# A quotient with an exponential seed, one factor and the gate on GpSimd, and divisions in the gaps of the rows

### Which function is being tuned?

```python
ek = exp(minimum(k, 30)); ekv = ek * v
num = scan_fwd(ekv) + scan_bwd(ekv) - ekv + exp(minimum(u + k, 30)) * v
den = scan_fwd(ek) + scan_bwd(ek) - ek + exp(minimum(u + k, 30))
cond(r) = sigmoid(r) * (num / maximum(den, 1e-8)) * (0.8 + 0.2 * tf)

# block 0: FFN with 4-bit weights, RMS norm
h = silu(base @ w_gate.T) * (base @ w_up.T)      # base = cond0(x), inner width 1408
y = h @ w_down.T
x = x + y / sqrt(mean(y * y) + 1e-6)
# block 1: layer norm of cond1(x), one of 64 tiles chosen per row by signs,
# 8 entries of the row mapped by a spline in the range of the tile's rows, added to x
x = x + spline_ffn(layernorm(cond1(x)))
```

### Which lines change?

The reciprocal's seed becomes an exponential of the denominator's bits, and the two factors get new constants. One factor, now without an added constant, is multiplied into the numerator by GpSimd (`factored`), which also multiplies the gate, raised by one on ScalarE, into the numerator for l = 0. VectorE keeps one operation for each step (`divide`). In the rows, the squares are taken at the start of a row, the division and the low halves of the input stand before the mix. In the last batch the steps stand at other pairs, and in the tail the turning of the ranges stands between the table look-ups.

```diff
-LAST_SCAN_AT = (-1, 2, 5, 8)
-LAST_WEIGH_AT = (0, 3, 6, 9)
-LAST_DIVIDE_AT = (1, 4, 7, 10)
+LAST_SCAN_AT = (-1, 2, 5, 7)
+LAST_WEIGH_AT = (0, 3, 6, 8)
+LAST_DIVIDE_AT = (2, 5, 8, 10)
...
+SEED_SCALE = -float(np.log(2.0)) / 2.0 ** 23
+SEED_BIAS = 127.0 * float(np.log(2.0)) - float(np.log(1.0307378))
+LEAD, ROOT, NEAR, REST_SQ = 0.32685756, 2.65032281, 0.88099305, 1.10915772
+SQUARES = ((float(np.sqrt(LEAD)), float(-np.sqrt(LEAD) * ROOT)), (1.0, -NEAR))
...
+                b, m, l = steps[k]
+                if l == 0:
+                    g.wait_ge(s["numerator_summed"], k + 1)
+                    g.wait_ge(s["gate_raised"], based_at[(b, m)] + 1)
+                    g.tensor_tensor(G[:, i, 1, :], G[:, i, 1, :], xTb[:, m, :], ALU.mult).then_inc(s["numerator_gated"], 1)
                 g.wait_ge(s["seed_ready"], k + 1)
                 g.tensor_tensor(EU[:, i, :], G[:, i, 0, :], F[:, i, 0, :], ALU.mult).then_inc(s["denominator_seeded"], 1)
-                g.wait_ge(s["numerator_summed"], k + 1)
+                if l == 0:
+                    g.wait_ge(s["numerator_gated"], based_at[(b, m)] + 1)
+                else:
+                    g.wait_ge(s["numerator_summed"], k + 1)
                 g.tensor_tensor(G[:, i, 1, :], G[:, i, 1, :], F[:, i, 0, :], ALU.mult).then_inc(s["numerator_seeded"], 1)
+
+            def factored(k):
+
+                i = k % 2
+                g.wait_ge(s["numerator_seeded"], k + 1)
+                g.wait_ge(s["factor_squared"], 2 * k + 1)
+                g.tensor_tensor(G[:, i, 1, :], G[:, i, 1, :], F[:, i, 0, :], ALU.mult).then_inc(s["numerator_factored"], 1)
...
-            def rows(t, first=True, second=True, cap=None, weigh=None):
+            def rows(t, first=True, second=True, cap=None, weigh=None, divide=None):
 
                 c, c1 = t % TC, (t - 1) % TC
                 if second:
                     g.wait_ge(s["variance_ready"], t)
                     g.tensor_tensor(stat[:, RSTD, c1:c1 + 1], stat[:, VAREPS, c1:c1 + 1], half[:, :], ALU.pow).then_inc(s["variance_root"], 1)
+                if divide is not None:
+                    factored(divide)
                 if first:
                     g.wait_ge(s["y_mean_square"], t + 1)
...
             def mix(b, i):
                 _, weigh, _, cap = mixing(b, i)
-                if cap is not None and i < PAIRS:
-                    exponentials(shares[cap])
                 if weigh is not None:
                     seeded(weigh)
 
+            def mix_first(b, i):
+                cap = mixing(b, i)[3]
+                if cap is not None:
+                    exponentials(shares[cap])
+
             def iteration(b, last):
+                mix_first(b, -1)
                 mix(b, -1)
                 for j in range(PAIRS):
                     e = PAIRS * b + j
                     if b > 0 and j == SELECT_AT:
                         select_slice(b - 1)
+                    if mixing(b, j)[2] is not None:
+                        factored(mixing(b, j)[2])
                     g.wait_ge(s["hidden_high"], e + 1)
                     g.tensor_tensor(h_lo[:, j, :], Tg[:, j % 2, :], h_hi[:, j, :], ALU.subtract).then_inc(s["hidden_low"], 1)
                     if b > 0 and j == 0:
                         rows(TC * b, first=False)
+                    mix_first(b, j)
                     if b == 0:
                         for i in unpack_with(j):
                             low_product(i)
                     mix(b, j)
                 for c in range(TC):
-                    rows(TC * b + c, second=c > 0, cap=mixing(b, PAIRS + c)[3], weigh=mixing(b, PAIRS + c)[1])
+                    rows(TC * b + c, second=c > 0, cap=mixing(b, PAIRS + c)[3], weigh=mixing(b, PAIRS + c)[1],
+                         divide=mixing(b, PAIRS + c)[2])
...
             def seed(k):
                 i = k % 2
                 a.wait_ge(s["denominator_floored"], k + 1)
-                a.activation(F[:, i, 0, :].bitcast(i32), G[:, i, 0, :].bitcast(i32), ACT.Copy, scale=-1.0, bias=SEED).then_inc(s["seed_ready"], 1)
+                a.activation(F[:, i, 0, :], G[:, i, 0, :].bitcast(i32), ACT.Exp, scale=SEED_SCALE, bias=SEED_BIAS).then_inc(s["seed_ready"], 1)
 
             def squares(k):
 
                 i = k % 2
                 a.wait_ge(s["numerator_seeded"], k + 1)
-                if k >= 1 and steps[k - 1][2] == 0:
-                    a.wait_ge(s["input_ready"], based_at[steps[k - 1][:2]] + 1)
-                elif k >= 1:
+                if k >= 1:
                     a.wait_ge(s["quotient_ready"], k)
-                for (sl, tt, _), dst in zip(factors, (work_ps, F[:, i, 0, :])):
-                    a.activation(dst, EU[:, i, :], ACT.Square, scale=-sl, bias=sl + tt).then_inc(s["factor_squared"], 1)
+                for (scale, bias), dst in zip(SQUARES, (F[:, i, 0, :], work_ps)):
+                    a.activation(dst, EU[:, i, :], ACT.Square, scale=scale, bias=bias).then_inc(s["factor_squared"], 1)
 
             def tanh_x(b, m):
                 if m == 0:
                     a.wait_ge(s["channels_loaded"], 16 * (b + 1))
                 a.activation(xTb[:, m, :], xTb[:, m, :], ACT.Tanh, scale=0.5).then_inc(s["gate_tanh_ready"], 1)
+                a.wait_ge(s["gate_tanh_ready"], based_at[(b, m)] + 1)
+                a.activation(xTb[:, m, :], xTb[:, m, :], ACT.Identity, bias=1.0).then_inc(s["gate_raised"], 1)
...
+                if first and mixes[2] is not None:
+                    squares(mixes[2])
                 if first:
                     a.wait_ge(s["y_ready"], t + 1)
...
-                    if mixes[2] is not None:
-                        squares(mixes[2])
                     a.wait_ge(s["mixed_ready"], t + 1)
...
-                if weigh is not None and steps[weigh][2] == 0:
-                    tanh_x(*steps[weigh][:2])
+                if scan is not None and steps[scan][2] == 0:
+                    tanh_x(*steps[scan][:2])
...
             look_up(range(4))
             turn_chosen(B - 1)
-            look_up(range(4, 8))
+            look_up(range(4, 5))
             pe.wait_ge(s["ranges_updated"], B)
             for i in range(2):
                 nc.tensor.transpose(ps[0:TILES, 3, P * i:P * (i + 1)], run[:, i, :], ident[:, :]).then_inc(s["ranges_turned"], 1)
+            look_up(range(5, 6))
             pe.wait_ge(s["ranges_in_parts"], 3)
+            pe.wait_ge(s["chosen_copied"], B)
             for c in range(NCH):
                 last = nc.tensor.matmul(ps[:, Y0 + 1, 12 * c:12 * (c + 1)], ohT[:, c * P:(c + 1) * P],
                                         look_part[:, :, :].rearrange("p a b -> p (a b)"), start=True, stop=True)
             last.then_inc(s["range_looked_up"], 1)
+            look_up(range(6, 8))
...
-            def first_factor(k):
-
-                if k is not None:
-                    i = k % 2
-                    v.wait_ge(s["numerator_seeded"], k + 1)
-                    v.wait_ge(s["factor_squared"], 2 * k + 1)
-                    nc.vector.scalar_tensor_tensor(work_ps, work_ps, factors[0][2], G[:, i, 1, :],
-                                                   ALU.add, ALU.mult).then_inc(s["first_factor_applied"], 1)
-
-            def second_factor(k):
+            def divide(k):
 
                 if k is not None:
                     b, m, l = steps[k]
                     i = k % 2
-                    v.wait_ge(s["first_factor_applied"], k + 1)
+                    v.wait_ge(s["numerator_factored"], k + 1)
                     v.wait_ge(s["factor_squared"], 2 * k + 2)
                     if l == 1 and b > 0:
                         v.wait_ge(s["quotient_turned"], TC * b)
-                    nc.vector.scalar_tensor_tensor(q1[:, m, :] if l else work_ps, F[:, i, 0, :], factors[1][2],
-                                                   work_ps, ALU.add, ALU.mult).then_inc(s["quotient_ready"], 1)
-
-            def gate_input(k):
-
-                if k is not None and steps[k][2] == 0:
-                    b, m, _ = steps[k]
-                    v.wait_ge(s["quotient_ready"], k + 1)
-                    v.wait_ge(s["gate_tanh_ready"], based_at[(b, m)] + 1)
-                    nc.vector.scalar_tensor_tensor(xTb[:, m, :], xTb[:, m, :], 1.0, work_ps, ALU.add, ALU.mult).then_inc(s["input_ready"], 1)
+                    nc.vector.scalar_tensor_tensor(q1[:, m, :] if l else xTb[:, m, :], work_ps, REST_SQ,
+                                                   G[:, i, 1, :], ALU.add, ALU.mult).then_inc(s["quotient_ready"], 1)
 
             def weigh_and_divide(w, r):
 
 
                 add_own(w)
-                first_factor(r)
+                divide(r)
                 floor_under(w)
-                second_factor(r)
-                gate_input(r)
-
-            def divide(k):
-                first_factor(k)
-                second_factor(k)
-                gate_input(k)
...
                 if not first:
-                    first_factor(r)
```

(31 more changed lines are left out.)

### What does the profiler show before the change?

How to read it: one execution, slowest core, us unless ns; L and a number is a source line. 1 busy time by engine, 2 the same in 40 slices (tenths; PEclk the granted TensorE clock), 3 DMA queues, 4 the chain that set the end, 5 groups by cost and what they waited for, 6 DMA issues and landing times.

```text
span 614.9 us, 6121 instructions
## 1 busy us (share of the span) xinstructions
PE 409.6 (67%) x1866; PEld 183.8 (30%) x1878; DVE 506.5 (82%) x712; ACT 326.5 (53%) x628; POOL 364.2 (59%) x299
## 2 busy tenths in 40 slices
PE   0000156767779678879957896998678789997800
PEld 0000022323234234333423342434233334453500
DVE  3999858999998788999977889998867776676587
ACT  2654525455556667445477663646865433357505
POOL 2474777777775636847547377645664364435136
PEclk9999997898899789989998999899798889998555
DMA  7400020000051020000100200000000000040004
GB/s 256 182 18 17 1 86 2 16 18 17 18 202 56 1 86 17 19 17 19 34 17 1 85 19 17 28 24 19 19 0 18 18 0 1 3 174 0 1 1 104
DMA packets 14513, 25.06 MB, mean 41 GB/s; under 512 B 3152, under 2 KB 3344, under 8 KB 14480
## 3 DMA queue, kind: packets, MB, share of 16 engines
q1 hardware_dynamic: 13040, 24.62, 11.4%
q0 software_dynamic: 1440, 0.04, 0.7%
HBM read 20.42 MB, written 4.24 MB: 40 GB/s over the span
## 4 chain that ended last, share of the span: by engine, by line
DVE 43%; issue 21%; POOL 12%; ACT 10%; PE 8%; POOLq 0%; DVEq 0%; ACTq 0%
DVE F L1034 10%; DVE G L1041 6%; DVE F L1050 3%; DVE ps L1058 3%; DVE G L1066 3%; DVE Tg L1268 2%; DVE Tg L1264 2%; POOL EU L428 2%; POOL G L430 2%; POOL G L426 2%; PE ps L885 2%; DVE ps L1086 1%; DVE wg_lo L1010 1%; ACT Tg L770 1%; PE ps L940 1%
## 5 line engine op out<-in xcount | busy, mean ns | idle before, releaser
L835 PE MATMUL ps<-base_hi,wg_hi 128*128 128x512 f16 x352 | 142.8, 406 | 87.9 <-DVE Tg L1264 50.2
L836 PE MATMUL ps<-base_lo,wg_hi 128*128 128x512 f16 x352 | 142.7, 406 | 0.0
L837 PE MATMUL ps<-base_hi,wg_lo 128*128 128x512 f16 x352 | 142.1, 404 | 0.0
L532 POOL TENSOR_TENSOR h_lo<-Tg,h_hi 128x512 f16<-128x512 f32 x44 | 52.0, 1182 | 112.2 <-ACT h_hi L788 112.0
L788 ACT ACTIVATE h_hi<-Tg 128x512 f16<-128x512 f32 x44 | 27.6, 628 | 117.8 <-DVE Tg L1268 117.8
L938 PE MATMUL ps<-wd_hi,h_hi 128*128 128x512 f16 x176 | 69.4, 394 | 26.3 <-DVE xf L1188 21.2
L1041 DVE TENSOR_TENSOR_SCAN G<-ps,F 128x512 f32<-128x512 f32 x64 | 78.9, 1275 | 1.1
L835 PEld LDWEIGHTS ps<-base_hi,wg_hi 128*128 128x128 f16 x352 | 36.2, 103 | 144.8 <-DVE Tg L1264 61.5
L419 POOL TENSOR_TENSOR ekv<-E,vs 128x512 f32<-128x512 f32 x32 | 40.7, 1270 | 52.8 <-ACT E L582 34.3
L940 PE MATMUL ps<-wd_hi,h_lo 128*128 128x512 f16 x176 | 69.0, 392 | 0.6
L939 PE MATMUL ps<-wd_lo,h_hi 128*128 128x512 bf16 x164 | 64.5, 393 | 0.0
(11 more groups left out here) (169 smaller groups left out, 887.9 us busy)
## 6 DMA issues: line engine op xcount, KB each, us to landing
kbuf<-in_kT SPq DMA_DIRECT2D x32, 256.0 KB, 3.1
xTb<-in_xT SPq DMA_DIRECT2D x4, 1024.0 KB, 5.1
z<-in_x SPq DMA_DIRECT2D x4, 1024.0 KB, 9.4
out<-z SPq DMA_DIRECT2D x16, 256.0 KB, 2.6
h_lo<-in_gu_pack SPq DMA_DIRECT2D x1, 704.0 KB, 6.6
xf<-in_gu_scale SPq DMA_DIRECT2D x1, 704.0 KB, 7.8
z<-in_dn_pack SPq DMA_DIRECT2D x1, 640.0 KB, 11.4
h_hi<-in_dn_scale SPq DMA_DIRECT2D x1, 640.0 KB, 11.9
```

The lines of the kernel that those rows point to most:

```text
L532: g.tensor_tensor(h_lo[:, j, :], Tg[:, j % 2, :], h_hi[:, j, :], ALU.subtract).then_inc(s["hidden_low"], 1)
L835: nc.tensor.matmul(dst, wg_hi[:, m, cols], base_hi[:, m, :], start=(m == 0), stop=False)
L836: nc.tensor.matmul(dst, wg_hi[:, m, cols], base_lo[:, m, :], start=False, stop=False)
L837: return nc.tensor.matmul(dst, wg_lo[:, m, cols], base_hi[:, m, :], start=False, stop=(m == CT - 1))
```

### How fast was the old version?

| what | before |
|---|---|
| time, median of 3 runs | 617.07 us (617.06 to 617.1) |
| the profiled execution's own time | 616.68 us |
| its span | 614.9 us |
| VectorE (DVE) busy | 506.5 us (82%) |
| TensorE (PE) busy | 409.6 us (67%) |
| GpSimd (POOL) busy | 364.2 us (59%) |
| ScalarE (ACT) busy | 326.5 us (53%) |
| chain that ended last, by engine | DVE 43%, issue 21%, POOL 12%, ACT 10%, PE 8% |

### What was predicted before the run?

VectorE was taken to set the pace in the hidden stages. Hidden stages -11, rows 0, prologue +2 and tail -3 sum to -12 us, giving 605 us, with a range of 594 to 614 us.

### Did it help?

New time over old: 1.002, so close to no change.

The kernel became slightly slower: 618.14 us (median of 20 runs) against 617.09 us before, a ratio of 1.002 with a 95% interval of 1.0013 to 1.0027. The profiled executions have spans of 615.9 us and 614.9 us.

The account below looks back on a forecast made before the run.

Parts of the forecast that it names:

- the hidden stages: Hidden stages of batches 0 to 2: VectorE is the limit, six removed operations per batch save 12 us, counted as 11.
- The prologue: Before the first silu: GpSimd gets eight more products ahead of the input's low half, partly in idle time: 2 us lost.
- The rows: Row stages: the saved 4 us and the division put into the tanh wait about pay for GpSimd's later root: 0.
- The tail: Kernel's end: ranges turned before the last table look-ups recover about 3 of 4.6 us that VectorE waits for TensorE.
- The way to the other side: GpSimd's longer queue limits rows (4 us lost per batch) and prologue (10 us): about 625 us; chance of slower 0.14.

### Why was the prediction wrong?

**The main cause.** All that the change took away or reordered was worth 22.7 us, and the 48 products that GpSimd took over for it cost 23.7 us. With those products left out (and with them the factor and the gate) the kernel took 594.47 us, against 617.1 us before and 618.14 us with them. They keep GpSimd busy for 62.6 us (424.9 against 362.3 us), and over a third of that stood on the path: 6.9 us in the prologue, 9.6 in the rows of batches 0 to 2, 5.1 in the hidden stages of these batches and 2.4 in that of batch 3 (the tail is 0.2 us shorter with them).

**The step that failed: the hidden stages (forecast -11 us, measured +1.4).** This term makes up 12.4 of the 13 us between forecast and outcome; the misses of the other terms nearly cancel. A hidden stage runs here from a batch's first silu to its last hidden product. The prediction took VectorE's 27.5 busy us in 30 as proof that each removed operation shortens these stages by its length, and put the cost of GpSimd's products in them at nothing. In a pair with a division, ScalarE runs five operations from the hidden product to the next silu, and the gate's tanh is the last; VectorE already waited 0.59 us for it, right behind the operation that the change removed. Without it VectorE waited 1.18 us. Six removed operations per batch were counted here; two of them stand behind the last hidden product, so four of 0.69 us, 2.8 us of VectorE, fall in each stage. Even with GpSimd's products left out the stages of batches 1 and 2 became only 0.5 us shorter each, and VectorE still waited 1.18 us in such a pair. That of batch 0 became 2.7 us shorter. So of 8.3 us removed 3.7 came back, and the products on GpSimd took 5.1 us from the same stages. With only the tanh moved ahead of the step's other work in ScalarE's queue the kernel before went from 617.23 to 605.4 us, with every VectorE operation still in it: the gain that was sought in fewer operations lay in the order on another engine.

**What then still kept the removed operations from paying.** With the tanh first in both kernels, where this wait is gone, the changed one takes 610.3 us and the one before 605.4. The hidden stages of batches 1 and 2 are then equally long in both (129.5 and 129.6 us together), that of batch 0 is 5.6 us longer in the changed kernel. A VectorE operation on SBUF alone takes longer beside GpSimd: the cap of the side input (its minimum with 30), 32 instructions that did not change, took 16.1 us before the change and 26.0 us after it. So of the 33 us of removed operations VectorE got 22.6 us of busy time back; with the products on GpSimd left out it got 33.6 (472.9 us busy, against 506.5 before). In the hidden stage of batch 1, with the tanh first, the caps took 4.98 in place of 3.14 us, and VectorE's busy time fell only from 62.60 to 62.04 us. No run kept the products on GpSimd and took this stretching away, so its share of each stage is read from the traces. The Trainium skill ("SBUF — State Buffer", section "Who interferes with whom") states that a VectorE instruction in a two-port mode, or one with two SBUF inputs against a GpSimd instruction that reads SBUF, contends for a shared port pair: the one that was issued first holds it and the other is blocked until it has finished. A VectorE instruction with at most one SBUF input outside those modes does not contend. The trace agrees: with both inputs in SBUF a product that started 0.5 us after a GpSimd instruction of 3.53 us took 3.56 us, and with one input in PSUM, at the same place, 0.69 us.

**The prologue (forecast +2 us, measured +5.4).** The mechanism was right and the term too small: I took part of the eight products to lie in GpSimd's idle time. With these eight done by VectorE again, on operands in PSUM, the first silu came at 93.7 us, not 97.6 (before: 92.2). Where the remaining 1.5 us come from stays open.

**The rows (forecast 0, measured +0.7 us for three batches).** Right in the sum: the prediction set a relief of VectorE against GpSimd's longer queue. Without the products the rows took 8.9 us less than before; the products gave back 9.6 us. The path was only in part the one given, that the root of the mean square stands behind a gate product and a factor. With the root taken ahead of the factor the kernel took 618.59 us, no less. VectorE's wait for the root rose from 18.3 to 40.9 us, and with the products left out it was still 32.1 us, so most of the rise is not theirs. The change also moved the division's squares on ScalarE ahead of the row's own, where they wait for GpSimd (3.31 us in the third row of batch 0, and 3.24 us with the products left out), and a relieved VectorE comes to the wait earlier; no run separated the two.

**The tail (forecast -3 us, measured -2.8).** Right: VectorE's wait for the turned ranges fell from 4.6 to 0.8 us. No run undid this reordering alone, and one removed operation lies in the same stretch.

**Batch 3 (not counted, measured -3.8 us).** Its steps were moved to other pairs and lost operations as well. VectorE waited 10.3 us in this stage for the division's squares before the change, and 6.1 us for GpSimd's factor after it. The two were not separated; without GpSimd's products this stage gained 6.1 us.

**The way to the other side.** The prediction named GpSimd's queue in the rows and the prologue as the way to a slower kernel, at 625 us. That sum still held the hidden stages' gain of 11 us. The prologue did lose 5.4 us and the rows 0.7, less than it feared, and the hidden stages' gain did not come.

### What carries over to other kernels?

A high busy share does not make an engine's every operation count: look behind the operation that is to go, and if the next instruction waits there for another engine, follow that engine's queue; reordering it may be the better change, as here (11.8 us for two swapped lines). Price an operation that moves to GpSimd by three things: its own length, what stands behind it in GpSimd's queue, and the VectorE operations on SBUF that will now meet a busy GpSimd. To learn what a trade is worth, run it once with the added side left out.

### What was not expected of the hardware?

How far a busy GpSimd stretches unchanged VectorE instructions: the cap took 0.40 to 0.43 us while GpSimd was idle and up to 1.74 us in the prologue of the changed kernel. Before the change 27 of the 32 caps had that short length, after it 12. Eight bit operations on the down weights took 7.93 us, not 5.60. In these traces only VectorE operations with all tensors in SBUF show it; the ones with a PSUM operand keep their length (about 0.7 us for a product of 128x512).
